# Sixty-eight transpositions of the identity on TensorE at the start, and one mask addition of the first batch moved ahead on GpSimd

### Which function is being tuned?

```python
emb = jax.nn.silu(_sin_emb(timestep)) @ W_ada + b_ada          # "modulation"
scale, shift = jnp.split(emb[:, None, :], 2, axis=-1)
x = _ln(src) * (1.0 + scale) + shift
q, k, v = heads(x @ Wq + bq), heads(x @ Wk + bk), heads(x @ Wv + bv)
scores = jnp.einsum('bhqd,bhkd->bhqk', q / math.sqrt(HEAD_DIM), k) + attention_bias
scores = jnp.where(src_mask, -jnp.inf, scores)
probs = jax.nn.softmax(scores, axis=-1)
x = x + (ctx(probs, v) @ Wo + bo)
h = _ln(x) * g2 + beta2
x = x + _gelu2(h @ W1 + b1) @ W2 + b2                          # then the gated response
```

### Which lines change?

After the constants are made, PE transposes the identity 60 times into a PSUM bank that nothing uses yet, before it waits for its first data, and 8 times more between the modulation and the first projection. On POOL the second group of the mask of batch 0 is added before the inverse deviation and the normalisation of batch 1; other batches keep their order.

```diff
@@ POOL, body(b, n)
                 if main:
                     mask_values(b)
                     add_mask(b, 0)
+                if n == 0:
+                    add_mask(b, 1)
                 if n is None or n + 1 < B:
                     inv_std(b.plus(1))
                     normalise_x(b.plus(1))
-                if main:
+                if n is None or 1 <= n < B:
                     add_mask(b, 1)
@@ PE, ahead of its loop
+            def keep_running(times):
+                for _ in range(times):
+                    nc.tensor.transpose(bank[0][:, 0:P], ident[:], ident[:])
+
             first = Batch(0)
+            pe.wait_ge(s_const, 1)
+            keep_running(60)
             bias_rows()
             x_transpose(first)
             ada()
+            keep_running(8)
             project_qk(first, 0)
             project_qk(first, 1)
             scores(first, 0)
```

### What does the profiler show before the change?

One profiled execution on the slowest core, in us unless ns is written; L12 is line 12 of the kernel. 1 busy time (PEld: TensorE's weight loads), 2 busy tenths in 40 slices (PEclk: granted clock), 3 DMA queues, 4 the chain that ended last, 5 costly groups with the idle time before them and its releaser, 6 DMA issues. The chain is left out here.

```text
span 1367.8 us, 39618 instructions
## 1 busy us (share of the span) xinstructions
PE 1321.2 (97%) x11936; PEld 1119.3 (82%) x11936; DVE 1075.3 (79%) x3638; ACT 1071.8 (78%) x2664; POOL 871.5 (64%) x874
## 2 busy tenths in 40 slices
PE   4999999999999999999999998789999999999997
PEld 3777777777777777777777776579999999999997
DVE  4777777787877777778778777578888888888885
ACT  1788888888888888888888886777777777777773
POOL 4999989989999998998999998311222222122210
PEclk9999999999999999999999999989999999999998
DMA  9546656555564665655556482101010110111100
GB/s 289 184 152 200 191 161 207 166 188 181 169 210 152 197 191 159 208 164 187 181 169 210 154 259 70 32 24 40 31 46 31 35 42 31 46 31 41 36 24 32
DMA packets 182670, 175.07 MB, mean 128 GB/s; under 512 B 15552, under 2 KB 182112, under 8 KB 182624
## 3 DMA queue, kind: packets, MB, share of 16 engines
q1 hardware_dynamic: 181248, 173.64, 40.1%
q10 hardware_dynamic: 1376, 0.85, 0.2%
HBM read 157.69 MB, written 16.78 MB: 128 GB/s over the span
## 5 line engine op out<-in xcount | busy, mean ns | idle before, releaser
L428 POOL TENSOR_TENSOR ring<-ring,maskv 128x1024 f32<-128x1024 f32 x256 | 600.0, 2373 | 12.4 <-DMA ring<-in_fside 5.1
L912 ACT ACTIVATE ring<-ring,nmax 128x256 f32<-128x256 f32 x1024 | 452.5, 501 | 24.6 <-DVE nmax L606 24.6
L606 DVE CUSTOM_DVE_ANT_0 ring<-bank,ring 128x256 f32<-128x256 f32 x1024 | 373.0, 418 | 90.4 <-PE bank L1176 73.5
L917 ACT ACTIVATE pT<-bank 128x512 f32<-128x512 f32 x416 | 239.5, 592 | 103.5 <-PE bank L1191 103.4
L1191 PE MATMUL bank<-ident,ring 128*128 128x128 f32 x2048 | 292.6, 278 | 1.4 <-ACT pT L917 1.1
L1191 PEld LDWEIGHTS bank<-ident,ring 128*128 128x128 f32 x2048 | 231.9, 143 | 70.6 <-issue 47.9
L1047 ACT ACTIVATE work<-bank,b1t 128x256 f32<-128x256 f32 x256 | 107.6, 476 | 109.0 <-PE bank L1390 109.0
L1176 PE MATMUL bank<-work 32*128 32x256 f32 x2048 | 148.4, 404 | 6.0 <-DVE nmax L606 5.2
L1390 PE MATMUL bank<-hT_high,w_high 128*128 128x256 f32 x512 | 147.9, 289 | 3.4 <-DVE hT_rest L781 3.4
L1403 PE MATMUL bank<-w_high,gT_high 128*128 128x256 f32 x512 | 148.1, 289 | 0.0
L1403 PE MATMUL bank<-w_rest,gT_high 128*128 128x256 f32 x512 | 145.3, 284 | 0.0
(11 more groups left out here) (162 smaller groups left out, 2730.5 us busy)
## 6 DMA issues: line engine op xcount, KB each, us to landing
ring<-in_fside SPq DMA_DIRECT2D x128, 1024.0 KB, 7.7
xt<-in_x SPq DMA_DIRECT2D x32, 256.0 KB, 3.2
x_d<-x2s SPq DMA_DIRECT2D x32, 256.0 KB, 7.8
work<-x_d SPq DMA_DIRECT2D x32, 256.0 KB, 2.8
out<-pT SPq DMA_DIRECT2D x32, 256.0 KB, 2.2
mk<-in_mask SPq DMA_DIRECT2D x32, 64.0 KB, 6.7
w<-in_W SPq DMA_DIRECT2D x2, 1024.0 KB, 10.5
wada<-in_W_ada SPq DMA_DIRECT2D x1, 512.0 KB, 8.1
```

What stands on the lines that cost most here:

```text
L428: nc.gpsimd.tensor_tensor(v, v, m, ALU.add).then_inc(s_masked, 1)
L606: nc.vector.tensor_tensor_reduce(out=v, in0=score_ps[h % HG][:, qt], in1=v, scale=-1.0, scalar=ROW_MAX_NEG, op0=ALU.add, op1=ALU.min, accu ...
L912: nc.scalar.activation(v, v, ACT.Exp, bias=nmax[:, b.par, h, qt:qt + 1], scale=-1.0).then_inc(s_exp, 1)
L917: nc.scalar.activation(pT[:, h % (2 * HG)], tp_ps[h % 2], ACT.Copy).then_inc(s_pta, 1)
```

### How fast was the old version?

| | |
|---|---|
| time, median of 3 runs | 1368.19 us (1367.77 to 1368.98) |
| the profiled execution: its own time, its span | 1369.96 us, 1367.8 us |
| PE busy, share of the span | 1321.2 us, 97% |
| DVE, ACT, POOL busy | 1075.3 us, 1071.8 us, 871.5 us |
| first matmul of PE (L1133), us from the start | 14.12 |
| the 16 matmuls of the modulation (L1127): start, duration | 15.43, 3.46 us |
| idle of PE ahead of the first scores of the last batch's last group, at 847.40 us | 4.61 us, ended by DVE |

### What did the forecast say?

PE, never idle in steady attention, was taken to bound the kernel, with batch 1's normalisation on POOL limiting its body's start. 2.2 us there plus 0.2 us for the clock made 2.4 us less: 1365.8 us, range 1364.0 to 1367.7.

### What happened to the run time?

About level: a run takes 0.17% less time than it did.

The kernel after takes 1366.60 us (median of 19 runs, 1364.20 to 1369.43), the kernel before 1368.88 us in the same comparison (19 runs, 1365.71 to 1371.27). The ratio is 0.9983, with a 95% interval of 0.9975 to 0.9990: 0.17% less, about 2.3 us. Runs of one kernel lie up to 5.6 us apart, more than the effect; so the times are read beside the positions of single instructions in the traces.

What follows compares the result with a forecast made beforehand.

Steps and rivals of the forecast that it cites:

- what brings PE's loop forward at the start reaches the end almost whole: Steady attention: PE has no idle time (52.00 of 52 us), POOL some (47.58), so a gain at the start lasts.
- the projection gives back 1.72 us and the modulation perhaps as much: Start-up on PE: full clock lets PE enter its body 1.7 to 3.7 us earlier than 34.58 us.
- The forecast's way to be slower: Start-up: half-clock transpositions outlast the data's arrival, delay modulation some 2.5 us; clock falls longer in PE's body; about 1371 us.
- the moved additions hold the normalisation until about 32.3 us and leave the body a gain of at most 2.2 us: POOL before PE's body: mask additions until 29.4 us, then batch 1's normalisation, which PE's body must wait for.
- the moved additions fill POOL's 4.43 us of idle time: POOL at the start: additions of about 4.65 us take that idle time; later mask groups come some 4.4 us earlier.
- PE and DVE did not wait for the masks: Later mask groups: coming some 4.4 us earlier doesn't help PE and DVE, which weren't waiting for them.
- the clock falls for about as long as before, with 0.2 us gained: Start of PE's body: idle time lowers the clock again for about as long; 0.2 us less, half a microsecond open.

### Why was the prediction right, and which term was mis-sized?

The forecast was 1365.8 us, a gain of 2.4 us, from a body of PE that starts 2.2 us earlier and 0.2 us for the clock. Measured were 1366.6 us and about 2.3 us (0.17%, interval 0.10 to 0.25%). That they agree this closely is in part luck: in the traces the body starts 2.55 us earlier, but the clock takes 0.87 us of that away, and 1.68 us are left where 2.4 were forecast. The mark in what follows is PE's back-transposition in the body of batch 0 (at 58.29 us before); from there PE works without idle time until its long wait in the last batch.

**Main cause of the outcome.** The transpositions bring PE to full clock before the first data come: the first projection takes 1.99 us instead of 3.71, the modulation 1.87 instead of 3.46, and the residual that PE's body waited for is ready 4.17 us earlier. The moved mask group takes much of this back. It puts 4.6 us of additions ahead of the normalisation of batch 1, so that PE's body starts only 2.55 us earlier, after 2.49 us of idle time, and at the mark attention is 1.7 us ahead. With the transpositions alone it is 4.2 us ahead there, and the kernel takes 1362.93 us, 0.39% (0.25 to 0.52%) below before. With the moved group alone no difference can be told (ratio 0.9997, 0.9985 to 1.0009).

**The step that what brings PE's loop forward at the start reaches the end almost whole: right, as far as the end of attention.** The 1.68 us at 56.6 us of the span are still 1.66 us at 845.7 us; PE is busy in 52.00 of 52 us of the steady part in both kernels. From the mark to the end of PE's long wait in the last batch it takes 789.1 us in all five traces.

**The step that the projection gives back 1.72 us and the modulation perhaps as much: right, and a little short in sum.** They gave back 1.72 and 1.59 us. The small matmuls ahead of the modulation gave 0.86 us more, 0.24 of it because they started earlier (13.88 against 14.12 us). So the residual came 4.17 us earlier, where the forecast had 1.7 to 3.7 us; POOL was later, so this didn't change the outcome. The forecast's way to be slower, transpositions that stay at half clock and end after the data have come, didn't occur: they sped up on the way, from 6 a us to 12, and ended at 11.90 us, 1.99 us before the first data.

**The step that the moved additions hold the normalisation until about 32.3 us and leave the body a gain of at most 2.2 us: right in mechanism, 0.35 us too little.** The normalisation ended at 31.98 us; the data of the first mask group had come 0.26 us earlier.

**The step that the moved additions fill POOL's 4.43 us of idle time: only true of the kernel before.** That idle time was a wait for statistics that DVE delivers after PE's projections. With PE faster it shrinks to 0.53 us by itself, as the run with the transpositions alone shows; the moved group brings POOL's next batch forward by 0.44 us there, and not by the 4.4 us that the forecast took. That PE and DVE did not wait for the masks was right: moved or not, the path from the body's start to the mark is 23.7 us where PE works some 3.4 us of it at half clock (23.71 before, 23.66 with either half of the change alone).

**The step that the clock falls for about as long as before, with 0.2 us gained, for which the forecast gave no working: this is the mis-sized term.** In both kernels the clock fell some 0.9 us after PE's last matmul ahead of its wait. But with the wait at 2.49 us, against 0.88 before, it stayed at half for 6.8 us instead of 3.4, and PE worked 5.3 us of its body at half instead of 3.4; body start to mark took 24.58 us instead of 23.71. The term was a loss of 0.87 us, not a gain of 0.2. With 20 more transpositions ahead of the body the clock stayed at full; this stretch took 22.05 us and the kernel 1364.78 us (ratio 0.9971, 0.9959 to 0.9983). PE's idle time within the stretch was the same 1.4 us, so the clock is the cause, and not DVE or ACT.

**What stays open.** Attention is 1.7 us ahead in the one pair of traces, and the timed difference is 2.3 us with an interval of 1.4 to 3.4. Both agree, but which part of the 0.6 us is the scatter of the clock, at the start and in the last batch, wasn't tried. What follows PE's long wait in the last batch took from 517.4 to 518.3 us in four of the traces, with 3.4 us at half clock behind that wait, and 520.4 us in the one of the kernel before, with 6.8 us. Fewer transpositions than 60, the 60 without the 8 after the modulation, and holding the clock with POOL in its old order weren't tried either.

### What carries over to other kernels?

Keeping PE running before its first data shortens a start-up chain of PE and DVE, and the gain is kept where PE is saturated afterwards; what it can meet first is another engine's order. An idle time seen in the profile before is not a place to put work if the same change speeds up what ended it: ask who ended it, and re-read it at the new speed. Moving work ahead of an engine's hand-over to the bottleneck costs twice where the longer wait also keeps the bottleneck's clock low for longer: here 6.8 us instead of 3.4.

### What did the runs show of the hardware that was not expected?

Transpositions of an identity alone raised PE's granted clock. With no other work on PE they went from 6 or 7 a us to 11 or 12, and with 20 of them ahead of PE's body the clock stayed at 1.00 there, where it fell in the other four traces. When they sped up differed between executions: from 7 us on in the traces of the whole change and of the transpositions alone, and only after 9 us in the run with 20 more, which are issued only later; in all three the first began at 3.77 or 3.78 us.

The clock at the start differs from execution to execution of near-equal PE programs: the second projection took 1.99 us in the kernel before and 3.78 us with the moved mask group alone, though it started within 0.16 us of the same time, and the first took 1.99 us after the change but 3.76 us in the run with 20 more transpositions. With the same 60 transpositions ahead, the clock held through the modulation in two traces and fell in it in one (1.00 up to 16 us, 0.50 between 16 and 18 us), though PE is shown busy from 14.36 us on. What let it fall in that one wasn't tried. The Trainium skill notes ("TensorE: Matmul & The Clock Gate", What you observe) that the change to full clock comes at a point that varies by about 0.5 us either way from run to run. Here it differed by more: by some 2 us between like trains of 60 transpositions, and still more between the kernel before and the one with the moved group alone, where PE also had idle times: it was at full clock from the second projection's start (26.08 us) in one, and still at half at its end (30.02 us) in the other.

The granted clock in the windows reads 1.00 until its first recorded fall, also where PE runs at half: in the kernel before, it is 1.00 in this window, in which the first projection takes 3.71 us:

```profile
21.00:25.00 4.00, 3.58 (x8) 2.36 (x8) 1.20 (x2) 0.00 (x0) 3.72 (x2) 1.00 1.10 348
```

At the start of a span the durations of like matmuls tell the clock, not that column.
